# Keep-warm products of the gate layers issued as sets of four, one for each 32-column strip of the array

### What is the reference?

```
x = x + L0(gn(x)); x = x + L1(gn(x)); x = x + L2(gn(x))   # three gate layers
x = x + L3(gn(x))                                         # scan over the columns

L0..L2: u = (mean, max, std) of each channel;  med = median(u) over all channels
        z = sum_k (u - med)**3 * cfc_w;  g = sigmoid(z / sqrt(1 + eps) * bn_w + bn_b);  x * g
L3:     y = Wc @ prev + b;  y = where(y >= 0, y, a * y);  cur = y + x_i
        forward over 32 columns, then backward, 1024 channels
```

### Which lines change?

A product of 128 stationary columns and 512 moving columns becomes sets of four products. Each of the four loads 32 stationary columns, uses one 32-column strip of the array and writes its own 32 partitions of the bank. In a call with count 4 a product has 128 moving columns, elsewhere 256. Each strip is passed `count * 512` columns in all, as many as each column of the whole array was before. One product of old becomes 16 in the calls with count 4 and 8 in the others.

```diff
             def keep_warm(count, bank):
 
-                for _ in range(count):
-                    pe.matmul(bank[:, :], ones_bf[:, :], ones_bf[:, :].unsqueeze(1).broadcast_to([P, 4, P]), start=True, stop=True)
+
+                width = P if count == 4 else 2 * P
+                wide = ones_bf[:, :].unsqueeze(1).broadcast_to([P, width // P, P])
+                for _ in range(count * 512 // width):
+                    for lane in range(0, P, 32):
+                        pe.matmul(bank[lane:lane + 32, 0:width], ones_bf[:, lane:lane + 32], wide, start=True, stop=True)
```

### Where does the old version spend its time?

One profiled execution on the slowest core, in us unless ns is written; L12 is line 12 of the kernel. 1 busy time (PEld: TensorE's weight loads), 2 busy tenths in 40 slices (PEclk: granted clock), 3 DMA queues, 4 the chain that ended last, 5 costly groups with the idle time before them and its releaser, 6 DMA issues.

```text
span 342.9 us, 19035 instructions; the slowest of 8 cores (328.8 to 342.9 us)
## 1 busy us (share of the span) xinstructions
PE 289.2 (84%) x8558; PEld 253.3 (74%) x8558; DVE 259.9 (76%) x1330; ACT 50.7 (15%) x131; POOL 114.4 (33%) x272
## 2 busy tenths in 40 slices
PE   5676885978687778899999899889988989998895
PEld 5552432424676777899998899888988978998895
DVE  2584698688688988888877787777877767787675
ACT  5556946581000000000000000000000000000000
POOL 7461134247799899400000000022211121212121
PEclk9998998787899999999999999999999999999999
DMA  7997000000000000000000000000010000100011
GB/s 181 276 246 276 13 1 2 0 0 0 3 4 4 5 5 4 4 4 5 6 4 7 4 4 5 4 6 35 7 33 33 7 34 4 37 4 34 6 35 33
DMA packets 5312, 11.76 MB, mean 34 GB/s; under 512 B 1112, under 2 KB 1264, under 8 KB 5232
## 3 DMA queue, kind: packets, MB, share of 16 engines
q1 hardware_dynamic: 5232, 10.56, 10.4%
HBM read 8.46 MB, written 2.10 MB: 31 GB/s over the span
## 4 chain that ended last, share of the span: by engine, by line
PE 60%; DVE 22%; issue 8%; SPq 4%; DMA 4%; ACT 2%; DVEq 0%; ACTq 0%
PE ps_out L711 26%; PE ps_out L712 25%; DVE state L1082 5%; PE ps_out L609 4%; DVE y L1095 4%; DMA w_raw<-w_t 4%; DVE state L1115 3%; PE ps_out L701 3%; DVE bent L1101 2%; SPq L306 2%; ACT signs_sb L569 1%; SPq L307 1%; DVE cube L1044 1%; PE ps_values L655 1%; DVE spread L1036 1%
## 5 line engine op out<-in xcount | busy, mean ns | idle before, releaser
L711 PE MATMUL ps_out<-state,w_hi 128*128 128x48 bf16 x3968 | 221.1, 184 | 19.7 <-DVE state L1082 10.0
L711 PEld LDWEIGHTS ps_out<-state,w_hi 128*128 128x128 f16 x3968 | 208.5, 96 | 23.8 <-DVE state L1082 15.3
L712 PE MATMUL ps_out<-state,w_lo 128*128 128x48 bf16 x3968 | 220.1, 184 | 6.1 <-issue 6.0
L712 PEld LDWEIGHTS ps_out<-state,w_lo 128*128 128x128 f16 x3968 | 209.1, 96 | 10.9 <-issue 10.1
L1095 DVE TENSOR_REDUCE y<-ps_out 128x16 f32<-128x48 f32 x310 | 72.0, 234 | 47.1 <-PE ps_out L712 46.2
L1082 DVE TENSOR_TENSOR state<-state 128x32 f32<-128x32 f32 (+1 forms) x368 | 79.8, 217 | 4.3
L488 POOL TENSOR_SCALAR out_sb<-state,state_scale 128x128 f32<-128x128 f32 x32 | 12.0, 374 | 168.3 <-DVE state L1082 168.2
L1101 DVE SCALAR_TENSOR_TENSOR bent<-y,slope 128x48 f32<-128x48 f32 x186 | 52.2, 281 | 2.3
L1115 DVE SCALAR_TENSOR_TENSOR state<-bent,w_unit,state 128x48 f32<-128x48 f32 x183 | 52.4, 286 | 0.0
L609 PE MATMUL ps_out<-ones_bf 128*128 128x512 bf16 x136 | 39.3, 431 | 0.0
L701 PE MATMUL ps_out<-bias_places,bias_parts 128*128 128x48 bf16 x310 | 31.3, 195 | 2.3 <-DVE g_shift L1073 1.0
(11 more groups left out here) (199 smaller groups left out, 190.8 us busy)
## 6 DMA issues: line engine op xcount, KB each, us to landing
w_raw<-w_t SPq DMA_DIRECT2D x8, 512.0 KB, 14.8
x_sb<-x_own SPq DMA_DIRECT2D x8, 256.0 KB, 7.6
other_sb<-x_other SPq DMA_DIRECT2D x8, 256.0 KB, 7.9
out_cols<-out_sb SPq DMA_DIRECT2D x7, 256.0 KB, 2.6
out_cols<-out_sb SPq DMA_DIRECT2D x1, 192.0 KB, 1.9
params<-gates SPq DMA_DIRECT2D x1, 60.0 KB, 5.4
bias_rows<-conv_bias SPq DMA_DIRECT2D x3, 4.0 KB
out_cols<-out_sb SPq DMA_DIRECT2D x1, 48.0 KB, 1.5
```

The lines of the kernel that those rows point to most:

```text
L711: pe.matmul(out_tile(q, o), w_hi[:, k, lanes], parts, start=False, stop=False)
L712: last = pe.matmul(out_tile(q, o), w_lo[:, k, lanes], parts, start=False, stop=ends)
```

### What were the times without the change?

| what | value |
|---|---|
| time, median of 3 runs | 342.03 us (341.11 to 342.45) |
| the profiled execution's own time beside its span | slowest core 342.9 us (the cores: 328.8 to 342.9 us) |
| TensorE busy | 289.2 us (84%) |
| VectorE busy | 259.9 us (76%) |
| keep-warm products (L609) | 136 of 512 columns, 39.3 us busy, 4% of the chain that ended last |
| mean granted TensorE clock, slowest core | 0.968 |
| mean granted TensorE clock, core 2 (shortest span) | 0.984 |

### What was predicted before the run?

The prediction took a chain of small operations across engines to bound the gate layers. Issue costs of 4 to 5 us, against a clock gain of about 4 us at less than even odds, left about +2 us: 344.0 us, range 337 to 351.

### Did it help?

Slower: a run takes 1.6% more time than it did.

| | before | changed |
|---|---|---|
| time, median | 341.57 us (4 runs, 335.69 to 342.45) | 344.53 us (4 runs, 342.43 to 345.24) |
| ratio | | 1.0155, 95% interval 1.0096 to 1.0214: slower; whether by 2% is unclear |
| profiled execution, slowest core | 342.9 us | 340.6 us |
| keep-warm products, TensorE busy in them | 136, 39.3 us | 1,472, 40.5 us |

What follows compares the result with a forecast made beforehand.

Steps and rivals of the forecast that it cites:

- the growth of the rounds: Gate layers: each short round grows by some 0.45 us; with first calls, about 1.6 us per layer.
- the sum: Gate layers: 4 to 5 us lost to issue, about 4 us possible from the clock; net about +2 us.
- The cost lies in issue, and lengthens the median rounds.: Gate layers, calls with count 4: issuing 64 products costs time, so a short round grows by some 0.45 us.
- Products start 0.025 us apart, so 64 take 1.6 us and each short round grows by 0.45 us.: Gate layers, calls with count 4: at the scan's spacing, at least 1.6 us against 0.86 us for four wide products.
- Four strips run side by side.: Other calls: a set of four takes 0.10 us against 0.107 us; the opposite failure has one chance in ten.
- A held clock would give back 4 us, at less than even odds.: Eight-product call gives back 1.7 us, work behind it perhaps 2 to 3 us, if strips hold the clock up.
- The case for the other side, at 336.5 us.: Gate layers: strips keep full clock and issue closer, rounds don't grow, 4 us and more won; faster by over 0.5%: 0.33.

### Why was the prediction right in direction and too small?

Forecast was 344.0 us from 342.03, 2 us slower as the likeliest case; measured was a ratio of 1.0155, or 5.3 us of 341.57. That the direction came out right is partly luck: the growth of the rounds that was to make the kernel slower did not come as reckoned, and a cost that the sum did not hold took its place. The main cause of the slowdown is that TensorE ran out of instructions in the first gate layer: its runs of short products stop there for 0.6 to 3.6 us, at the same two places of the instruction stream, 256 instructions apart, or on some cores at the first of them alone. These holes make 2.95 us a core in that layer, and each ends 1.2 to 1.6 us after a 16 KB packet has landed on the instruction queue. On five of eight cores a stretch at half clock followed and 1.3 to 1.7 us more were lost; that the holes brought the clock down is likely but not shown. Together that is the 3.9 us by which the first layer's stretch up to its median grew, from 9.04 to 12.95 us. With strips kept and each product given 512 columns, so that 544 products do what 1,472 did, no hole was left and the stretch was 9.3 us.

- **The cost lies in issue, and lengthens the median rounds.** Right in that the number of products costs time, and in the rounds: with 256 columns there, so that they hold half as many products, the excess over the kernel before fell from 1.55% to 0.26%. Without strips but with the same 1,472 products it was 1.41%, where longer spacing adds to the holes. Wrong in how: the loss is holes, not longer spacing.
- **Products start 0.025 us apart, so 64 take 1.6 us and each short round grows by 0.45 us.** This step failed. Strips issue faster than the scan's products: 64 took 1.08 us, and a round without a hole kept its 1.22 us. The forecast spread the loss evenly over three layers, 1.6 us each; measured were 3.9 us in the first, and only 0.3 us each in the stretches that end at the second and third layers' median products. Products of the whole array do start 25 ns apart, as read from the scan; but even with 1,472 of those the third layer's stretch grew by 0.8 us, half of what the sum had for a layer, and on seven of eight cores the second's too. The Trainium skill, page "TensorE: Matmul & The Clock Gate", section "Wait — 56ns, not 53.3ns?", states that starts never come closer than about 25 ns; the whole-array run agrees, the strips (1.01 us of the chain for 64, 16 ns each) do not.
- **The term that was missing: supply of instructions.** The page before showed an instruction queue of 66 packets, and the sum gave it no price. One product became 8 or 16, and so did its instructions; the queue grew to 77 packets, each a possible stop where the products before it are short. On each core 128 strips need about 2 us, and no two of the queue's packets start less than 3.2 us apart. Holes cost little where they fell into rounds in which TensorE waits for VectorE and ScalarE anyway: in the changed kernel's third layer one lay inside a round of 2.4 us, as long as that round was before.
- **Four strips run side by side.** Right: busy time in the keep-warm products was 39.3 us before and 40.5 us after.
- **A held clock would give back 4 us, at less than even odds.** It did not happen. At the boundary behind the second layer the call with count 8 took 3.53 us (3.43 before), and the stretch to the third layer's transposes grew by 1.4 us, with a spell of 10.2 us at half clock on six of eight cores where before none had one longer than 6.8 us there. With whole products in as many instructions no core had the long spell there and the stretch was 7.8 us, near the 7.7 before; with strips of 512 columns four cores had it and the stretch was 8.5 us; with strips of 256 columns everywhere three had it and the stretch was 8.1 us; with whole products in the first layer alone one had it and the stretch was 7.9 us. That points to strips bringing the clock back later, but it depends on where a spell begins, and no run fixed that: it stays open, for at most 1.4 of the 5.9 us by which the gate layers grew.
- **The case for the other side, at 336.5 us.** Its number does not follow from its terms: 4 us and a little more from 342.03 us is about 338, and 336.5 lies outside the stated range, which begins at 337. Its premise that strips issue closer together than the scan's products held; its premise that they hold the clock up did not.

### What carries over to other kernels?

Before cutting a product into many small ones, count its instructions as well as its columns: a run of short products with their own weight loads used up 256 instructions in about 2 us (128 products at 16 ns) here, the instruction queue's packets never started less than 3.2 us apart, and the next block then came late, latest while the DMA engines were busy with loads. Such a loss shows as idle time put down to "issue" (the engine waited for nothing that the profile shows) inside a run of equal instructions, at a fixed place of the instruction stream on every core; if it is there on all of them, look at the counts between the holes before looking at data or semaphores. Wider products that do the same work in fewer instructions took it away here: with 512 columns in each strip product no hole was left.

### What did the hardware show that was not expected?

Products in strips with loads of their own came at 16 ns on average, under the 25 ns of the whole array's: a call of 64 took 1.01 us of the chain. Inside a set of four the starts lie 2 to 5 ns apart, and about 45 ns pass to the next set.

The first hole took longer where the DMA engines were full: 1.1 to 2.6 us behind TensorE's 216th product, against 0.6 to 1.0 us in the later layers, where the DMA share was 0.01 to 0.04. The packets of the instruction queue took about as long in both places (0.9 to 1.4 us), but started later: 4.0 to 5.1 us after the 89th product, where by the count of 128 a block begins, against at most 1.3 us after such a place in the later layers. That the busy DMA delays the start is read from these times; no run moved the loads, so it is argued, not shown.
